# Edge kernel of a graph network: the first layer of the last full group of edges is computed in the opening

### What does this kernel compute?

```python
def _L0_gnn_ref(x, edge_index, edge_attr, W1f, b1f, W2f, b2f, W1m, b1m, W2m, b2m, g_int, beta_int, g_bn, beta_bn):
    src = edge_index[0]
    dst = edge_index[1]
    h = jnp.concatenate([x[dst], x[src], edge_attr], axis=1)
    gate = jax.nn.sigmoid(_bn(jax.nn.silu(h @ W1f + b1f) @ W2f + b2f, g_int, beta_int))
    msg = gate * (jax.nn.silu(h @ W1m + b1m) @ W2m + b2m)
    agg = jax.ops.segment_sum(msg, dst, num_segments=N)
    return jax.nn.relu(x + _bn(agg, g_bn, beta_bn))
```

### Which lines change?

The attributes of the last full group (group 38, `EARLY`) are loaded first of all, into `ea[1]`. TensorE transposes them and computes their four chunks before group 0's; ScalarE copies the chunks from PSUM into `hv[2]` and `hv[3]` in SBUF, which the edge stage doesn't use otherwise until the hidden values of groups 2 and 3 are loaded for the message stage. At group 38's turn TensorE only adds the gathered rows (`alone=True` starts the bank), VectorE adds the kept chunk to that, in SBUF, and silu reads SBUF. The short group's attributes have a buffer of their own, `ea_last`, loaded in the opening; they are transposed during group 37, and its first layer is computed into a bank as soon as VectorE has read group 38's rows from it. The loads of `hv[2]` and `hv[3]` move behind the storing of group 38's hidden values.

```diff
+                    load_ea(sp, EARLY, 1)
                     load_ea(sp, 0, 0)
...
+                    sp.dma_start(ea_last[:], edge_attr[NF * G:E]).then_inc(ea_last_in, 16)
...
+        early_h1 = [buf[:, k, :] for buf in hv[2:4] for k in range(KF)]
...
                     for b in range(4):
-                        load_hidden(sp, b, b)
+                        if b < 2:
+                            load_hidden(sp, b, b)
                         load_gates(sp, b, b)
                         step(NQUAD - 1, b, last=True)
+                        if b == 2:
+
+                            for n in (2, 3):
+                                load_hidden(sp, n, n)
...
+                    def keep_early(chunks):
+                        for c in chunks:
+                            act.wait_ge(early_psum, c + 1)
+                            nc.scalar.copy(early_h1[c], p_h1[c][:]).then_inc(early_kept, 1)
...
-                    ea_hi(0, 0)
+                    ea_hi(0, 1)
+                    keep_early(range(KF))
+                    ea_hi(1, 0)
+                    keep_early(range(KF, C))
...
+                        if last and b == 2:
+                            for c in range(C):
+                                dve.wait_ge(h1_psum, C * g + c + 1)
+                                nc.vector.tensor_tensor(early_h1[c], p_h1[c][:], early_h1[c],
+                                                        ALU.add).then_inc(early_sum, 1)
...
                         if first and b == 0:
-
+                            pe.wait_ge(eaT_lo, KF * 2)
                             for c in range(C):
-                                first_layer(g, b, c, True, w)
-                            transpose_ea(1, 0, 1)
+                                pe.wait_ge(early_kept, c + 1)
+                                first_layer(b % 2, c, G)
+                            transpose_ea(0, 1)
...
+                        if last and b == 2:
+                            for c in range(C):
+                                bank_free(g, c)
+                                add_rows(g, b, c, False, alone=True)
+                            pe.wait_ge(eaT_lo, KF * NG)
+                            for c in range(C):
+                                pe.wait_ge(early_sum, c + 1)
+                                first_layer(0, c, LAST)
+                            second_layer(g, G)
+                            return
+                        if last and b == 3:
+                            for c in range(C):
+                                add_rows(g, b, c, True)
+                            second_layer(g, LAST)
+                            return
...
+                    def early_group():
+
+                        pe.wait_ge(ea_in[1], 16)
+                        for k in range(KF):
+                            for t, n in tiles(False):
+                                last = nc.tensor.transpose(p_eaT[k][:, t * TE:t * TE + n],
+                                                           ea[1][0:n, t, k * P:(k + 1) * P], ident[0:n, 0:n])
+                            last.then_inc(eaT_psum, 1)
+                        pe.wait_ge(w1_split, 2)
+                        pe.wait_ge(eaT_lo, KF)
+                        for c in range(C):
+                            if c == KF:
+                                transpose_ea(0, 0)
+                            first_layer(1, c, G, alone=True).then_inc(early_psum, 1)
```

More of the change, by code:

```diff
@@ L40, in gnn_moe @@
     PASSES = ((0, 0), (0, 1), (1, 0))
+    EARLY = NF - 1
+    assert NG == NF + 1 and EARLY % 4 == 2
     table_dst = nc.dram_tensor("table_dst", (N, F2), F32, kind="Internal").ap()
@@ L78, in gnn_moe @@
         ea_in = sems(whole, "ea_in0", "ea_in1")
+        ea_last_in, = sems(whole, "ea_last_in")
         idx_in, idx_ok = sems(whole, "idx_in", "idx_ok")
@@ L100, in gnn_moe @@
         ea = [sb(edge_mem, f"ea{b}", [TE, T, F], side="right") for b in range(2)]
+        ea_last = sb(edge_mem, "ea_last", [LAST, F], side="right")
         row_ids = sb(edge_mem, "row_ids", [NG, 2, G], side="right")
@@ L108, in tiles, with load_ea @@
             return [(0, LAST)] if short else [(t, TE) for t in range(T)]
[L110 to L114, removed]
+        def load_ea(sp, g, b):
+            sp.dma_start(ea[b][:], ea_v[g]).then_inc(ea_in[b], 16)
         def gather_dst(pool, b, short=False):
@@ L378, in gnn_moe @@
             (counted, active_ok, eaT_psum, eaT_hi, eaT_lo, summed_ok, h1_psum, silu_ok, h_lo_ok,
-             hv_ok, zg_psum, zg_copied, zg_stats, gather_free) = sems(
+             hv_ok, zg_psum, zg_copied, zg_stats, gather_free, early_psum, early_kept, early_sum) = sems(
                 s, "counted", "active_ok", "eaT_psum", "eaT_hi_s", "eaT_lo_s", "summed_ok", "h1_psum",
-                "silu_ok", "h_lo_ok", "hv_ok", "zg_psum", "zg_copied", "zg_stats", "gather_free")
+                "silu_ok", "h_lo_ok", "hv_ok", "zg_psum", "zg_copied", "zg_stats", "gather_free",
+                "early_psum", "early_kept", "early_sum")
             with nc.Block(no_gpsimd_drain=True) as block:
@@ L395, in step @@
                         g = 4 * i + b
-                        if not (last and b >= 2):
-                            sp.wait_ge(eaT_psum, KF * g + KF)
-                            load_ea(sp, g + 2, b % 2, last and b == 1)
+                        if not last:
+                            sp.wait_ge(eaT_psum, KF * (g + 1) + KF)
+                            load_ea(sp, g + 2, b % 2)
                         if not (first and b == 0):
@@ L402, in step @@
                         sp.dma_start(h_val[g], hv_st[b % 2][:]).then_inc(hv_stored[b % 2], 16)
+                    sp.wait_ge(eaT_psum, KF)
                     load_ea(sp, 1, 1)
@@ L453, in _, with ea_hi @@
                 def _(act):
-                    def ea_hi(g, par, w=G):
+                    def ea_hi(n, par, w=G):
                         for k in range(KF):
-                            act.wait_ge(eaT_psum, KF * g + k + 1)
+                            act.wait_ge(eaT_psum, KF * n + k + 1)
                             nc.scalar.copy(eaT_hl[par][0][:, k, 0:w], p_eaT[k][:, 0:w]).then_inc(eaT_hi, 1)
+                    def keep_early(chunks):
+                        for c in chunks:
+                            act.wait_ge(early_psum, c + 1)
+                            nc.scalar.copy(early_h1[c], p_h1[c][:]).then_inc(early_kept, 1)
                     def copy_gates(g, i, b, first=False, w=G):
@@ L473, in step @@
                             copy_gates(g - 1, i - 1, 3)
+                        early = last and b == 2
                         for k in range(KF):
-                            act.wait_ge(h1_psum, C * g + k + 1)
+                            if early:
+                                act.wait_ge(early_sum, k + 1)
+                                pre_act = early_h1[k]
+                            else:
+                                act.wait_ge(h1_psum, C * g + k + 1)
+                                pre_act = p_h1[k][:, 0:w]
@@ L476, in step @@
                             if not (first and b == 0):
                                 act.wait_ge(h_lo_ok, KF * g - KF + k + 1)
[L478 to L481, removed]
-                        for k in range(KF):
-                            act.wait_ge(h1_psum, C * g + KF + k + 1)
+                            nc.scalar.activation(h_hl[0][:, k, 0:w], pre_act, ACT.Silu)
@@ new lines, in step @@
+                            nc.scalar.activation(h_full[k][:, 0:w], pre_act, ACT.Silu).then_inc(silu_ok, 1)
+                        if last and b == 1:
+                            ea_hi(NF, 0, LAST)
+                        elif not (last and b >= 2):
+                            ea_hi(g + 2, (b + 1) % 2)
+                        for k in range(KF):
+                            if early:
+                                act.wait_ge(early_sum, KF + k + 1)
+                                pre_act = early_h1[KF + k]
+                            else:
+                                act.wait_ge(h1_psum, C * g + KF + k + 1)
+                                pre_act = p_h1[KF + k][:, 0:w]
@@ L484, in step @@
                             if not (first and b < 2):
                                 act.wait_ge(hv_stored[b % 2], 32 * i + 16 * (b // 2))
-                            nc.scalar.activation(hv_st[b % 2][:, k, 0:w], p_h1[KF + k][:, 0:w],
-                                                 ACT.Silu).then_inc(hv_ok, 1)
-                    ea_hi(0, 0)
+                            nc.scalar.activation(hv_st[b % 2][:, k, 0:w], pre_act, ACT.Silu).then_inc(hv_ok, 1)
+                    ea_hi(0, 1)
+                    keep_early(range(KF))
@@ L496, in _, with ea_lo @@
                 def _(dve):
-                    def ea_lo(g, par, w=G):
+                    def ea_lo(n, par, w=G):
                         for k in range(KF):
-                            dve.wait_ge(eaT_hi, KF * g + k + 1)
```

(74 more changed lines are left out.)

### What does the profiler show before the change?

One profiled execution on the slowest core, in us unless ns is written; L12 is line 12 of the kernel. 1 busy time (PEld: TensorE's weight loads), 2 busy tenths in 40 slices (PEclk: granted clock), 3 DMA queues, 4 the chain that ended last, 5 costly groups with the idle time before them and its releaser, 6 DMA issues. The chain is left out here.

```text
span 827.6 us, 14468 instructions
## 1 busy us (share of the span) xinstructions
PE 781.6 (94%) x4537; PEld 675.6 (82%) x4538; DVE 515.0 (62%) x887; ACT 453.5 (55%) x800; POOL 456.0 (55%) x381
## 2 busy tenths in 40 slices
PE   3869999999999999999999989999999995999998
PEld 3658888888888888888888878888888884899998
DVE  3347656566656555665665547778787876656664
ACT  2425555444555554445555467776767673746561
POOL 1578777777777777777777234545444461200000
PEclk9879999999999999999999989999999995999999
DMA  6789899999999999999999956665656532002101
GB/s 178 206 278 336 308 323 319 341 347 330 331 342 336 322 327 330 343 337 332 337 333 325 351 204 230 233 224 204 224 206 228 203 131 101 1 27 102 51 25 32
DMA packets 66430, 201.47 MB, mean 243 GB/s; under 512 B 9826, under 2 KB 17554, under 8 KB 66402
## 3 DMA queue, kind: packets, MB, share of 16 engines
q1 hardware_dynamic: 40266, 118.12, 40.4%
q0 software_dynamic: 25024, 81.94, 29.7%
q10 hardware_dynamic: 1112, 1.06, 0.5%
HBM read 155.93 MB, written 45.14 MB: 243 GB/s over the span
## 5 line engine op out<-in xcount | busy, mean ns | idle before, releaser
L119 POOL DMA_INDIRECT pre<-table_dst,idx x157 | 171.7, 1093 | 49.4 <-issue 47.6
L427 POOL DMA_INDIRECT from_src<-table_src,idx x157 | 164.7, 1049 | 47.9 <-issue 47.9
L355 POOL TENSOR_TENSOR hvT_lo<-hv,hvT_hi 128x1024 fp32r<-128x1024 f32 x40 | 99.4, 2487 | 114.3 <-ACT hvT_hi L350 114.3
L575 PE MATMUL p_h<-eaT_hi,w_hi 128*128 128x512 f32 (+1 forms) x320 | 136.3, 426 | 1.5 <-DVE eaT_lo L500 1.5
L524 DVE TENSOR_TENSOR pre<-pre,from_src 128x512 f32<-128x512 f32 (+1 forms) x157 | 98.8, 689 | 49.4 <-DMA from_src<-table_src,idx 49.3
L575 PE MATMUL p_h<-eaT_lo,w_hi 128*128 128x512 f32 (+1 forms) x320 | 126.1, 394 | 0.0
L575 PE MATMUL p_h<-eaT_hi,w_lo 128*128 128x512 f32 (+1 forms) x320 | 125.9, 393 | 0.0
L538 DVE TENSOR_TENSOR h_lo<-h_full,h_hi 128x512 fp32r<-128x512 f32 (+1 forms) x80 | 54.4, 680 | 100.1 <-ACT h_full L479 99.8
L584 PEld LDWEIGHTS p_h<-ident,pre 128*128 128x128 f32 x628 | 79.5, 142 | 29.9 <-DVE pre L524 9.1
L584 PE MATMUL p_h<-ident,pre 128*128 128x128 f32 x628 | 95.7, 276 | 8.0 <-DVE pre L524 8.0
L478 ACT ACTIVATE h_hi<-p_h 128x512 fp32r<-128x512 f32 (+1 forms) x80 | 47.1, 588 | 96.2 <-PE p_h L584 96.2
(11 more groups left out here) (217 smaller groups left out, 1687.9 us busy)
## 6 DMA issues: line engine op xcount, KB each, us to landing
h_val<-hv_st SPq DMA_DIRECT2D x40, 512.0 KB, 4.6
z_gate<-zg_st SPq DMA_DIRECT2D x40, 512.0 KB, 7.6
hv<-h_val SPq DMA_DIRECT2D x40, 512.0 KB, 4.4
gate<-z_gate SPq DMA_DIRECT2D x40, 512.0 KB, 3.3
ea<-in_edge_attr_dram SPq DMA_DIRECT2D x39, 512.0 KB, 6.9
raw<-in_L_ffn_W_dram SPq DMA_DIRECT2D x16, 512.0 KB, 4.5
pre<-table_dst,idx POOLq DMA_INDIRECT x157, 6.1
from_src<-table_src,idx POOLq DMA_INDIRECT x157, 6.8
```

What stands on the lines that cost most here:

```text
L119: pool.indirect_dma_start(pre[b][0:n, t, :], None, table_dst, bass.IndirectOffsetOnAxis(ap=idx[b][0:n, t:t + 1], axis=0)).then_inc(got_dst ...
L355: nc.gpsimd.tensor_tensor(hvT_hl[b % 2][1][:], hv[b][:], hvT_hl[b % 2][0][:], ALU.subtract).then_inc(hv_lo, 1)
L427: pool.indirect_dma_start(from_src[b][0:n, t, :], None, table_src, bass.IndirectOffsetOnAxis(ap=idx[b][0:n, T + t:T + t + 1], axis=0)).the ...
L575: nc.tensor.matmul(p_h1[c][:, 0:w], w1_hl[wp][:, k, c * P:(c + 1) * P], eaT_hl[b % 2][dp][:, k, 0:w], start=n == 0, stop=False)
```

### How long did it take before?

| | before |
|---|---|
| time, median of 3 runs | 830.79 us (829.05 to 832.3) |
| the profiled execution's own time | 829.45 us |
| its span | 827.6 us |
| TensorE (PE) busy | 781.6 us, 94% |
| VectorE (DVE) busy | 515.0 us, 62% |
| ScalarE (ACT) busy | 453.5 us, 55% |
| GpSimd (POOL) busy | 456.0 us, 55% |
| granted TensorE clock, mean | 0.971 of full |
| DMA, mean over the span | 243 GB/s |

### What did the forecast say?

TensorE was taken to set the edge stage's pace, gathers close behind. Group 38's 1.9 us and the short group's 1.8 us make 3.7 us, less 0.7 us for the clock: 3.0 us less, 827.8 us, range 825.0 to 830.8 us.

### Faster or slower?

Faster: a run takes 0.57% less time than it did.

| | before | after |
|---|---|---|
| time, median (6 runs each, taken together) | 830.53 us (829.04 to 833.59) | 825.88 us (824.86 to 828.09) |
| ratio | | 0.9943, 95% interval 0.9919 to 0.9967 |
| the profiled execution's own time, its span | 829.45 us, 827.6 us | 824.86 us, 823.1 us |
| TensorE busy, mean granted clock | 781.6 us, 0.971 | 781.7 us, 0.973 |

The account below looks back on a forecast made before the run.

Parts of the forecast that it names:

- The opening, counted as zero: Before group 0's rows: less pause for TensorE may return up to 1 us of clock, but later gather waits make it zero.
- The way to a slower kernel: Opening: group 2's attribute load delays group 0's gathers 2 us, clock loss adds, gather waits keep both; about 832 us, chance 0.07.
- Group 38's rows were held fixed at 469.8 us: End of edge stage: group 38's gathered rows are summed at 469.8, then VectorE has its statistics until 471.0.
- Group 38 itself, forecast 1.9 us: End of edge stage: after four additions and two splits, group 38's second layer starts near 475.3, not 477.22: 1.9 us.
- The short group, forecast 1.8 us: Behind group 38's second layer: without 24 narrow products, about 1.9 us remain of 3.7 us before its second layer: 1.8 us.
- The clock at group 38, counted as 0.7 us lost: TensorE nearly idle during VectorE's additions: an earlier clock fall lengthens the second layer some 1.5 us; at even odds 0.7 us.

### Why was the prediction right, and where its terms were off?

The main cause of the outcome: a first layer of 24 products, some 5.6 us of TensorE's time, left the end of the edge stage, where TensorE is busy almost without a break, for the opening, where TensorE was idle for 7.16 us before group 0's rows and is now idle for 0.97 us; and the short group's 24 narrow products moved into the wait for VectorE that this opened. With TensorE's busy time unchanged (781.6 and 781.7 us) the message stage ran 7.3 us ahead in the first pair of profiles and 6.4 us in the second (each kernel was profiled twice). Of the 7.3 us, 1.4 stood there after the opening, 0.8 came up to group 9, 0.4 in group 37, 2.6 in group 38, 1.9 in the short group and 0.1 behind it. The last stage, the experts', took 2.8 us of it back (2.6 in the second pair), and the kernel took 825.88 us and not 830.53, 4.65 us less.

The moved layer alone doesn't make the gain. With the short group's narrow products put back in their old place, and all else of the change kept, the kernel took 829.93 us against 831.21 of the kernel before, no gain clear of noise (ratio 0.9957 to 1.0017). With nothing but the opening kept busy, by products whose result nobody uses, it took 827.68 us against 831.21, a ratio of 0.9934 to 1.0008.

The forecast was 3.0 us less, 827.8 us in a range of 825.0 to 830.8 us, so it held. The mechanism was right, and in the number there is luck: the lead at the message stage was more than twice the 3.0 us of the forecast, and a loss that the forecast didn't have took a part of it back. Had the first pair's 7.3 us lasted to the end, the time would have been near 823 us (estimated from 830.53 less 7.3), below the range.

- **The opening, counted as zero, gave about 1.1 us.** The step said that TensorE would come to the rows with a better clock, but wait for gathers in the next groups and lose it. It failed in its second half. Group 1's second layer came 1.44 us earlier, of which 0.35 us belong to a first gather that this execution issued earlier: from the first gather to that place it took 37.91 us against 39.00. The kernel before with 24 discarded products in the idle time, and nothing else, needed 1.36 us less there than the kernel before, and was 1.67 us ahead at group 38's second layer. The 16 row products took 1.97 us at the high clock and not 3.67 at the low one; silu and split let 0.45 us of that through (from the rows to group 0's second layer 3.54 us and not 3.99), and that second layer itself took 2.9 us and not 3.7. In the first pair of profiles the lead even grew by 0.84 us up to group 9, where the kernel before twice waited for gathered rows and the changed one didn't; other executions of both kernels wait there too, so I don't count that to the change.
- **The way to a slower kernel** was an attribute load that falls among the gathers of group 0 and holds its rows up by 2 us. It didn't come: from the first gather to those rows it took 23.34 and 23.23 us in the two profiles of the changed kernel, against 23.19 and 23.20 before.
- **Group 38's rows were held fixed at 469.8 us.** I took the end of their sum in the old trace for a bound. It wasn't one: the sum ended at 466.3 us. Such a place differs between executions of one program: in a second profile of the kernel before the sum began 2.2 us earlier (465.09 against 467.30 us) and the gathers were issued 6.2 us earlier, with group 38's second layer only 0.2 us earlier. Whether the 512 KB load that left the stage had a share isn't shown: with such a load put back the sum began at 465.13 us, within the scatter of the profiles without it (463.85 to 465.80 us), and the time stayed at 825.99 us. So the lead that TensorE brought to group 38 was not taken back there.
- **Group 38 itself, forecast 1.9 us, gave 2.6.** From the end of group 37 on TensorE to group 38's second layer the changed kernel needs 5.15 us (466.84 to 471.99) against 7.72 before (469.50 to 477.22). The path was the forecast one: VectorE's statistics, four additions, two splits. The statistics end 1.5 us after TensorE is done with group 37, in both kernels. What follows them, the additions, the splits and the start of the second layer, was taken for 4.3 us (471.0 to 475.3) and measured 3.6 us (468.35 to 471.99).
- **Left out of the sum:** eight transposes of group 38's attributes left group 37, replaced by two narrow ones: the lead grew there from 2.23 to 2.66 us. The forecast had them in the opening, where they cost nothing, but not as a gain here.
- **The short group, forecast 1.8 us, gave 1.9** (7.14 less 5.23). Its narrow products now lie in TensorE's wait for VectorE. They do more there than the forecast knew: put back in their old place they cost 4.5 us of the median (829.93 against 825.46 us). In the one profile of that kernel it is 4.2 us from group 38's second layer to the message stage: 2.4 us for the narrow products and the short group's rows, 1.1 us for group 38's second layer, in which the clock fell, and 0.7 us behind them.
- **The clock at group 38, counted as 0.7 us lost, stayed at 1.00** through group 38's second layer in three of four profiles with the narrow products in the pause; in the fourth, the one with the extra load, it was down to 0.62 from 474 to 478 us, and the second layer took 4.48 us and not 2.98. So the price of 1.5 us was right where it came up; that the even odds were too high is suggested by one in four, not shown.
- **The loss in the experts' stage was not foreseen.** A 7.3 us lead became 4.5 us in the spans of the first pair. In the profile of the changed kernel and in its repetition the clock fell twice, behind 20 narrow gate products and behind ten narrow bias products, for some 3 us each. From the message stage's first transposes to the end it took 337.0 us in both of these. It took 334.3 us in the kernel before, 334.4 in its repetition, and again 334.3 in the changed kernel with the extra load. The last two had one fall each, behind the gate products, and made up for it where the clock rose earlier after the pause between the stages (in the kernel before: 0.59 from 704 to 708 us, 1.00 in its repetition). With both the early rise and both falls, in the kernel with the narrow products put back, it took 335.8 us; with neither, in the kernel before with the opening kept busy, 334.3. So the loss isn't a fixed price of the change. How often it strikes each kernel in executions that have no trace is open, and with it whether the loss belongs to the change at all; what is measured are the medians, 4.65 us, with an interval from 2.7 to 6.7 us.

The Trainium skill, TensorE: Matmul & The Clock Gate, section "What's actually happening", says that the low clock is the default and that activity releases it. The trace agrees: after the opening's idle 7.16 us the row products took 3.67 us, and 1.97 us after products had filled it. The same page's section "Why this matters for your kernels" puts drops in mid-kernel down to idle gaps between bursts of products. Here the clock also fell in the experts' stage, behind 2.35 us of narrow products with a wait of only 0.99 us.

### What carries over to other kernels?

Work that depends on nothing late can be moved from a stretch where the engine never rests into one where it waits. It doesn't give its whole length at the old place, since taking the kept result in again costs time: here 2.6 us of 5.6, because VectorE's additions became the path. On top comes the clock that the engine then has when the awaited data arrives. When an old trace shows data arriving just in time, look at whether the producer could have been earlier, in a second trace of the same program first, before taking the arrival for a bound. For a pause that a move opens (here for VectorE's additions) look for small independent products to fill it; here that made the difference between a gain and none clear of noise. And follow the gain to the end of the span: more than a third of the lead (2.8 of 7.3 us) was gone again behind clock falls in code that the change doesn't touch.

### What was not expected of the hardware?

- The clock fell behind narrow products although TensorE had no long pause: behind 20 products of 128x8 (2.35 us) the granted clock was 0.57 to 0.65 over four microseconds in five profiles, two of the changed kernel, one of the kernel before, one with the extra load and one with the short group's products put back. The wait just ahead of them was some 1 us, and TensorE was busy 5.99 us of the eight from 700 to 708 us in the changed kernel. With these products spread between full ones it stayed at 1.00 there, in one profile.
- The same program had the fall at one place in one execution and not in the next: 1.00 from 716 to 720 us in one profile of the kernel before, 0.65 from 713 to 717 us in another, although TensorE was just as busy around the narrow products ahead of it (6.05 us of the eight from 707.6 to 715.6 us, and 6.05 of the eight from 706 to 714).
- GpSimd's gathers ran at a pace of their own: two executions of one program, both with an idle 0.30 us before each gather, had issued group 38's at 454.29 and at 448.05 us, a difference of 6.2 us that the span (827.6 us in both) didn't show.
